# Softmax row sums taken from the value product by a column of ones, and a variance step moved from the vector to the scalar engine

## The edit

The values in SBUF get a 129th column of ones, so that the value product also gives the row sums, in column 128 of its output in PSUM. The exponentials no longer accumulate. DVE takes the reciprocal of the sums where they lie in PSUM, and a second DVE instruction multiplies it by the gate; both now wait for the value product. ACT's copy of the transposed probabilities no longer multiplies by the gate. The variance plus eps of chunks 3 to 7 moves from DVE to ACT. Each load of values now lands in pieces of 128 elements with a gap of one. POOL writes eps and the ones at the start. (Left out of the diff: the same banks named in another way.)

```diff
...
 
         x_sb = sb("x_sb", [P, CHUNKS, 2, D, 2])
         keys = sb("keys", [P, CHUNKS, ROWS])
-        values_sb = sb("values_sb", [P, CHUNKS, 2, 2, D])
+
+        values_sb = sb("values_sb", [P, CHUNKS, 2, 2, D + 1])
         x1 = sb("x1", [P, CHUNKS, 2, D, 2])
         y = sb("y", [P, CHUNKS, TILES, D])
 
...
         warm = sb("warm", [P, P], BF16)
         mask = sb("mask", [P, TILES, S], BF16)
         minus_half = sb("minus_half", [P, 2 * TILES])
+        eps = sb("eps", [P, 1])
         gates_in = sb("gates_in", [P, 2])
         gates = sb("gates", [P, 2])
         down_scale = sb("down_scale", [P, 1])
...
         xcT = sb("xcT", [P, 2, ROWS])
         rowmax = sb("rowmax", [P, CHUNKS, TILES])
         negmax = sb("negmax", [P, CHUNKS, TILES])
-        rowsum = sb("rowsum", [P, CHUNKS, TILES])
-        rrec = sb("rrec", [P, CHUNKS, TILES])
+        rrec = sb("rrec", [P, CHUNKS, 2, 2])
         probs = sb("probs", [P, 2, TILES, S])
         probsT = sb("probsT", [P, 2, 2, P])
 
...
 
         ps_t = psum("ps_t")
         ps_s = [psum(f"ps_s{i}") for i in range(2)]
-        ps_v = [[psum(f"ps_v{i}{u}") for u in range(2)] for i in range(2)]
+        ps_v = [stack.enter_context(nc.psum_tensor(f"ps_v{i}", [P, 2, 512], F32)) for i in range(2)]
         ps_x = psum("ps_x")
-        ps_g = [ps_x, ps_v[0][0], ps_v[0][1]]
+        ps_g = [ps_x[:], ps_v[0][:, 0], ps_v[0][:, 1]]
         ps_u = ps_s
-        ps_d = ps_v[1]
+        ps_d = [ps_v[1][:, 0], ps_v[1][:, 1], ps_t[:]]
+
+
+        def rowsum(c):
+            return ps_v[c % 2][:, :, 0:2 * (D + 1)].rearrange("p j (a e) -> p j a e", a=2)[:, :, :, D]
 
 
         def probsT_in_psum(c):
...
         bn1_done, vareps1_done, rstd1_done, xc_done = sem("bn1_done"), sem("vareps1_done"), sem("rstd1_done"), sem("xc_done")
         xT_in_psum, xT_copied = sem("xT_in_psum"), sem("xT_copied")
         scores_done, rowmax_done, negmax_done = sem("scores_done"), sem("rowmax_done"), sem("negmax_done")
-        probs_done, rrec_done = sem("probs_done"), sem("rrec_done")
+        probs_done, rsum_inverted, rrec_done = sem("probs_done"), sem("rsum_inverted"), sem("rrec_done")
+        ones_ready = sem("ones_ready")
         pT_in_psum, pT_copied, pv_done, x1_done = sem("pT_in_psum"), sem("pT_copied"), sem("pv_done"), sem("x1_done")
         bn2_done, moments2_done, rstd2_done, x1n_done = sem("bn2_done"), sem("moments2_done"), sem("rstd2_done"), sem("x1n_done")
         shift2_done, x1n_act_done = sem("shift2_done"), sem("x1n_act_done")
...
                 sp.dma_start(keys[:, c], keysT[c]).then_inc(keys_loaded[c], 16)
 
             def load_values(c):
-                sp.dma_start(values_sb[:, c].rearrange("p g h d -> p (g h d)"), vals[c]).then_inc(values_loaded[c], 16)
+                sp.dma_start(values_sb[:, c, :, :, 0:D], vals[c].rearrange("p (g h d) -> p g h d", g=2, h=2)).then_inc(values_loaded[c], 16)
 
             load_x(0)
             load_x(1)
...
             def values(c):
                 pe.wait_ge(pT_copied, c + 1)
                 pe.wait_ge(values_loaded[c], 16)
+                if c == 0:
+                    pe.wait_ge(ones_ready, 1)
                 if c >= 2:
                     pe.wait_ge(x1_done, c - 1)
                 for g in range(2):
                     for u, half in ((0, 0), (1, 1), (0, 1), (1, 0)):
                         rows = slice(64 * u, 64 * u + 64)
-                        mm = pe.matmul(ps_v[c % 2][u][64 * half:64 * half + 64, g * P:(g + 1) * P],
+                        mm = pe.matmul(ps_v[c % 2][64 * half:64 * half + 64, u, g * (D + 1):(g + 1) * (D + 1)],
                                        probsT[rows, c % 2, g, 64 * half:64 * half + 64], values_sb[rows, c, g, half, :],
                                        start=True, stop=True, skip_group_check=True)
                 mm.then_inc(pv_done, 1)
...
                 for t in range(TILES):
                     i = c * TILES + t
                     op = act.activation(probs[:, c % 2, t, :], ps_s[c % 2][:, t * S:(t + 1) * S], ACT.Exp, scale=rstd1[:, i:i + 1],
-                                        bias=negmax[:, c, t:t + 1], accum_out=rowsum[:, c, t:t + 1])
+                                        bias=negmax[:, c, t:t + 1])
                 op.then_inc(probs_done, 1)
 
             def copy_probsT(c):
                 act.wait_ge(pT_in_psum, c + 1)
                 if c >= 2:
                     act.wait_ge(pv_done, c - 1)
-                act.activation(probsT[:, c % 2].rearrange("p g q -> p (g q)"), probsT_in_psum(c),
-                               ACT.Copy, scale=gates[:, 0:1]).then_inc(pT_copied, 1)
+                act.copy(probsT[:, c % 2].rearrange("p g q -> p (g q)"), probsT_in_psum(c)).then_inc(pT_copied, 1)
+
+            def vareps_of_x(c):
+                i = slice(c * TILES, (c + 1) * TILES)
+                act.wait_ge(bn1_done, c)
+                act.activation(vareps1[:, i], mean_m2_1[:, i, 2], ACT.Identity, scale=1.0 / D, bias=eps[:]).then_inc(vareps1_done, 1)
 
             def high_part(c):
                 act.wait_ge(x1T_in_psum, c + 1)
...
                 op.then_inc(x1n_act_done, 1)
 
             def tanh_of_gates():
+                act.wait_ge(ones_ready, 1)
                 act.wait_ge(g_loaded, 16)
                 act.activation(gates[:], gates_in[:], ACT.Tanh).then_inc(gates_ready, 1)
                 act.wait_ge(gates_ready, 1)
...
                     tanh_of_gates()
                 if s + 2 < CHUNKS:
                     copy_xcT(s + 2)
+                if s + 3 < CHUNKS:
+                    vareps_of_x(s + 3)
                 copy_probsT(s)
             high_part(0)
             exponentials(LAST)
...
                     dve.tensor_tensor(xc[:, c].rearrange("p (a j) d -> p a j d", j=2), x_sb[:, c].rearrange("p a d j -> p a j d"), mean1(c),
                                       ALU.subtract).then_inc(xc_done, 1)
 
-            def vareps_of_x(c):
-                i = slice(c * TILES, (c + 1) * TILES)
-                dve.wait_ge(bn1_done, c)
-                dve.tensor_scalar(vareps1[:, i], mean_m2_1[:, i, 2], 1.0 / D, EPS, ALU.mult, ALU.add).then_inc(vareps1_done, 1)
-
             def row_maximum(c):
                 dve.wait_ge(scores_done, c + 1)
                 dve.tensor_reduce(rowmax[:, c], ps_s[c % 2][:, 0:TILES * S].rearrange("p (t s) -> p t s", t=TILES),
                                   AX_X, ALU.max, negate=True).then_inc(rowmax_done, 1)
 
+
             def row_reciprocal(c):
-                dve.wait_ge(probs_done, c + 1)
-                dve.reciprocal(rrec[:, c], rowsum[:, c]).then_inc(rrec_done, 1)
+                dve.wait_ge(pv_done, c + 1)
+                dve.reciprocal(rowsum(c), rowsum(c)).then_inc(rsum_inverted, 1)
+                dve.wait_ge(rsum_inverted, c + 1)
+                dve.tensor_scalar(rrec[:, c], rowsum(c), gates[:, 0:1], None, ALU.mult).then_inc(rrec_done, 1)
 
             def residual1(c):
-                dve.wait_ge(pv_done, c + 1)
                 dve.wait_ge(rrec_done, c + 1)
                 for a in range(2):
                     for j in range(2):
-                        t = 2 * a + j
-                        op = dve.scalar_tensor_tensor(out=x1[:, c, a, :, j], in0=ps_v[c % 2][j][:, a * P:(a + 1) * P],
-                                                      scalar=rrec[:, c, t:t + 1], in1=x_sb[:, c, a, :, j],
+                        op = dve.scalar_tensor_tensor(out=x1[:, c, a, :, j], in0=ps_v[c % 2][:, j, a * (D + 1):a * (D + 1) + D],
+                                                      scalar=rrec[:, c, j, a:a + 1], in1=x_sb[:, c, a, :, j],
                                                       op0=ALU.mult, op1=ALU.add)
                 op.then_inc(x1_done, 1)
 
...
             bn_stats1(2)
             for s in range(CHUNKS):
                 row_maximum(s)
-                if s >= 2:
-                    row_reciprocal(s - 2)
+                if s == 2:
+                    dve.wait_ge(gates_ready, 2)
                 if s + 3 < CHUNKS:
                     bn_stats1(s + 3)
                 elif s < LAST:
                     bn_stats2(s + 3 - CHUNKS)
                     moments2(s + 3 - CHUNKS)
                 if s >= 2:
+                    row_reciprocal(s - 2)
                     residual1(s - 2)
-                if s + 3 < CHUNKS:
-                    vareps_of_x(s + 3)
             low_part(0)
             row_reciprocal(LAST - 1)
             residual1(LAST - 1)
...
             moments2(2)
             row_reciprocal(LAST)
             residual1(LAST)
-            dve.wait_ge(gates_ready, 2)
             for n in range(UNITS):
                 c, k = n // HID, n % HID
                 up_times(n)
...
                 pool.tensor_tensor(hT_lo[:, m % 4], hidden(n), hT_hi[:, m % 4], ALU.subtract).then_inc(h_lo_done, 1)
 
             pool.wait_ge(pool_setup, 4)
+            pool.memset(eps[:], EPS)
```

(11 more changed lines are left out.)

## The program it belongs to

```python
x = x + tanh(g_xattn[0]) * attention(layernorm(x), ctx, ctx)      # scores * 128 ** -0.5, lower triangle, softmax
h = silu(n @ (w_gate / 127).T) * (n @ (w_up / 127).T)             # n = layernorm(x), eps = 1e-5
x = x + tanh(g_ffn[0]) * (h @ (w_down / 127).T)
```

## Where the time went without the edit

| what | before |
|---|---|
| median of 3 runs | 76.02 us |
| the profiled execution | 76.49 us, span 74.3 us |
| granted clock of PE | 1.00 |
| busy: PE, DVE, ACT, POOL | 65.9, 56.7, 52.2, 56.5 us |
| 14 to 18 us: PE, DVE, ACT, POOL busy of 4.00 | 3.80, 4.00, 3.96, 3.57 us |
| 34 to 38 us: PE, DVE, ACT, POOL busy of 4.00 | 4.00, 3.96, 2.89, 3.63 us |
| loads of values | 8 of 256.0 KB, 7.3 us from issue to landing |
| moved by DMA from 14 to 18 us | 387 GB/s |

### One profiled run, no edit

One profiled execution on the slowest core, in us unless ns is written; L12 is line 12 of the kernel. 1 busy time (PEld: TensorE's weight loads), 2 busy tenths in 40 slices (PEclk: granted clock), 3 DMA queues, 4 the chain that ended last, 5 costly groups with the idle time before them and its releaser, 6 DMA issues.

```text
span 74.3 us, 1971 instructions
## 1 busy us (share of the span) xinstructions
PE 65.9 (89%) x682; PEld 46.6 (63%) x682; DVE 56.7 (76%) x153; ACT 52.2 (70%) x141; POOL 56.5 (76%) x89
## 2 busy tenths in 40 slices
PE   4999689989998786999989989999999999999850
PEld 4998557666565552526746757658567677576740
DVE  1297663999999979899999599598694784973750
ACT  6003599999989977997588489587695896768000
POOL 5479698877979899999899959959969966186200
PEclk9999999999999999999999999999999999999999
DMA  0899999999950000000000400301103003012034
GB/s 12 286 261 245 377 405 401 386 388 386 386 189 10 4 9 0 0 0 0 0 0 0 150 0 0 141 0 69 72 0 141 9 0 141 0 56 89 0 141 141
DMA packets 5337, 9.10 MB, mean 122 GB/s; under 512 B 720, under 2 KB 1360, under 8 KB 5328
## 3 DMA queue, kind: packets, MB, share of 16 engines
q1 hardware_dynamic: 5328, 8.98, 34.3%
HBM read 6.88 MB, written 2.10 MB: 121 GB/s over the span
## 4 chain that ended last, share of the span: by engine, by line
PE 55%; ACT 19%; DVE 11%; issue 8%; POOLq 2%; POOL 2%; ACTq 0%
PE ps_v L319 13%; ACT probs L377 13%; PE ps_x L203 7%; PE ps_s L272 4%; PE ps_s L273 4%; PE ps_t L218 4%; PE ps_s L242 3%; PE ps_t L268 3%; PE ps_v L272 3%; PE ps_v L273 3%; PE ps_x L272 3%; DVE x1T_lo L505 3%; PE ps_s L233 2%; ACT xcT L369 2%; DVE hT L514 2%
## 5 line engine op out<-in xcount | busy, mean ns | idle before, releaser
L655 POOL TENSOR_TENSOR hT_lo<-hT,hT_hi 128x512 f16<-128x512 f32 x14 | 16.2, 1160 | 6.0 <-ACT hT_hi L405 5.9
L514 DVE TENSOR_TENSOR hT<-act_g,ps_s 128x512 f32<-128x512 f32 x16 | 10.8, 682 | 6.3 <-ACT act_g L396 6.3
L396 ACT ACTIVATE act_g<-ps_v 128x512 f32<-128x512 f32 x16 | 9.5, 600 | 7.5 <-PE ps_v L273 7.5
L377 ACT ACTIVATE probs<-ps_s,negmax,rstd 128x64 f32<-128x64 f32 x32 | 12.5, 407 | 0.0
L637 POOL TENSOR_SCALAR x1n<-x,negmean,rstd 128x128 f32<-128x128 f32 x22 | 9.7, 454 | 0.2
L486 DVE SCALAR_TENSOR_TENSOR x<-ps_v,rrec,x_sb 128x128 f32<-128x128 f32 x32 | 8.9, 341 | 0.5 <-PE ps_v L254 0.3
L272 PE MATMUL ps_s<-x1T_hi,wu 128*128 128x512 f16 x24 | 9.1, 380 | 0.2 <-DVE hT_whole L514 0.2
L273 PE MATMUL ps_s<-x1T_lo,wu 128*128 128x512 f16 x24 | 9.1, 379 | 0.0
L405 ACT CAST hT_hi<-hT 128x512 f16<-128x512 f32 x14 | 8.5, 610 | 0.5 <-DVE hT L514 0.5
L369 ACT ACTIVATE xcT<-ps_t 128x512 f32<-128x512 f32 x8 | 4.8, 604 | 5.6 <-PE ps_t L218 5.6
L319 PE MATMUL ps_v<-wd_half,hT_hi 128*128 128x128 f16 x58 | 8.1, 219 | 0.6 <-POOL hT_lo L655 0.6
(11 more groups left out here) (73 smaller groups left out, 150.9 us busy)
## 6 DMA issues: line engine op xcount, KB each, us to landing
x_sb<-in_x SPq DMA_DIRECT2D x8, 256.0 KB, 5.3
keys<-in_keysT SPq DMA_DIRECT2D x8, 256.0 KB, 6.0
values_sb<-in_vals SPq DMA_DIRECT2D x8, 256.0 KB, 7.3
out_y<-y SPq DMA_DIRECT2D x7, 256.0 KB, 2.0
out_y<-y SPq DMA_DIRECT2D x2, 128.0 KB, 1.7
wg_int<-in_w_gate SPq DMA_DIRECT2D x1, 192.0 KB, 9.1
wu_int<-in_w_up SPq DMA_DIRECT2D x1, 192.0 KB, 9.1
wd_int<-in_w_down SPq DMA_DIRECT2D x1, 192.0 KB, 9.0
```

What stands on the lines that cost most here:

```text
L377: op = act.activation(probs[:, c % 2, t, :], ps_s[c % 2][:, t * S:(t + 1) * S], ACT.Exp, scale=rstd1[:, i:i + 1], bias=negmax[:, c, t:t + ...
L396: act.activation(act_g[:, n % 3], ps_g[n % 3][:], ACT.Silu, scale=GATE_SCALE).then_inc(silu_done, 1)
L514: dve.tensor_tensor(hidden(n), act_g[:, n % 3], ps_u[n % 2][:], ALU.mult).then_inc(h_done, 1)
L655: pool.tensor_tensor(hT_lo[:, m % 4], hidden(n), hT_hi[:, m % 4], ALU.subtract).then_inc(h_lo_done, 1)
```

## Timing with the edit

Change in run time: +1.2%.

The changed kernel takes 77.03 us (median of 4 runs, 76.41 to 77.41) against 76.0 us (4 runs, 75.95 to 76.12): a ratio of 1.0119 (95% interval 1.0065 to 1.0172), slower by 1.2%. Repeated in a later session its median is 76.83 us over 12 runs (75.85 to 78.32) against 76.16 us; since ratios leave out runs more than 1.5% above their kernel's fastest, five of these 12 drop out of its ratio of 1.0042 (0.9996 to 1.0088), and the seven others have a median of 76.57 us against 76.12 us before. So the repeat by itself is not clear of noise; the first session is.

What follows compares the result with a forecast made beforehand. DVE's list of work was taken to set when PE gets its steady load. Terms of 2.4 - 1.6 - 0.3 - 0.38 gave about +0.1 us, plus 0.1 us for two risks: 76.2 us, range 75.3 to 77.1 us.

Steps and rivals of the forecast that it cites:

- the terms on DVE: DVE's list of work: 2.4 us added by reciprocal and gate product, 1.6 us removed with the variance step.
- the sum: Work added and removed before the feed-forward layer: 2.4 - 1.6 - 0.3 - 0.38, about +0.1 us.
- reciprocal, wait, gate product and wait: Added on DVE in every chunk: 0.46 to 0.5 us, 2.4 us more over seven chunks.
- removed variance step: Taken off DVE: 0.53 us between starts in a full stage, three of five in such stages, 1.6 us saved.
- the term for the loads: Value loads landing in four pieces, x of chunks 5 to 7 queued behind: 0.1 us together with the gate product's risk.
- a second one: Risk on DVE that the small gate product may wait for POOL; shares 0.1 us with the loads' risk.
- ACT's gain: Accumulator reads removed on ACT: 0.4 us a chunk; DVE's steady stages start some 0.3 us earlier, later ACT gains slack.
- ACT's ring: In attention on ACT: exponentials of a chunk, transposes and copy back, about 2.55 us a stage.

## Review

### Why the change was slower, and what the prediction had right

**The main cause.** The loads of values now land in pieces of 512 bytes, and x of chunks 5 to 7, which queues behind them, reaches DVE late; and DVE, whose list sets when the feed-forward layer begins, no longer has any slack to absorb that. Both halves were shown. The pieces alone, in the old kernel, cost almost nothing: 76.18 against 76.08 us, although DVE waited 1.4 us for x. The whole change with x on time costs almost nothing either: 76.19 us with the values loaded in whole runs, 76.28 us with the pieces kept and the values issued one step later, against 76.07 us. The two together are slower by 1.0 us (77.03 against 76.0 us) and in a repeat, on another chip than the two with x on time, by 0.7 us (76.83 against 76.16 us). How x comes late is in the profile: for chunk 7, SyncE issued its load at 10.63 instead of 9.83 us, because a load in pieces took it mostly 0.55 to 0.62 us to issue instead of 0.43 us and the load of keys behind it was longer too; then the load took 7.5 instead of 6.8 us to land.

**The direction was right, the terms on DVE were sized well, and the sum had some luck.** The prediction forecast slower, at 76.2 us in a range of 75.3 to 77.1 us, and the measured 77.03 us lies near its upper end. It added up DVE's work: reciprocal, wait, gate product and wait at 0.46 to 0.5 us measured 0.47 us (16.10 to 16.57 us). The removed variance step was put at 0.53 us in each of three stages; of that, 0.11 us a stage is left as a gain, since a stage went from 2.61 to 2.50 us. With x on time, the statistics of chunk 7 begin at 17.62 and 17.64 instead of 18.38 us, and the list from there to the first product of the feed-forward layer takes 14.29 and 14.23 instead of 13.77 us: most of what is won early is given back. The prediction's sum was +0.1 us, and with x on time the kernel comes out 0.1 to 0.2 us above before (76.19 and 76.28 against 76.07 us). That they agree so closely is luck in part. The span, in which all of the sum's terms lie, is 0.4 to 0.6 us longer with x on time (medians of 74.35 and 74.5 against 73.9 us); the time outside the span, of which the prediction says nothing, is 0.35 us shorter (1.8 us in every run, against 2.1 to 2.2 us).

**The step that failed is the term for the loads.** The prediction named the risk that x queues behind the pieces, and gave it 0.1 us together with a second one. It measured about 0.6 us: the repeated changed kernel's 76.83 us less the 76.19 and 76.28 us with x on time (0.64 and 0.55 us; 0.45 and 0.51 us when the longest runs are left out, as the ratios do: 76.57 less 76.12 and 76.06 us). That the time still fell into the range is owed to the range's width. The prediction reckoned with the queue alone; that SyncE takes longer to issue the pieces, which made x of chunk 7 0.80 us later before it was queued, was no part of it. The rate from 14 to 18 us fell from 387 to 344 GB/s. If the values are a third of the bytes in that stretch and the rest moved as before, three equal parts take 3/344 in all and the two others 2/387 of it, which leaves some 280 GB/s for the pieces (an estimate from these two rates). The Trainium skill, on the page "DMA: Bandwidth & Descriptors", section "Specifications", gives 512 bytes as the smallest transfer at line rate; the trace does not agree here, as loads in pieces of just that size, at 516 bytes' distance in SBUF, lowered the rate by 11%. Whether the size or the distance costs it, no run separates.

**Why the same lateness was free before.** The variance step on DVE ended only as POOL's centring did, at a cost of 0.53 us between starts in a full stage. That wait was slack in disguise: when x came late, in the old kernel with the pieces alone, DVE began the step later, some 0.2 us before POOL was done instead of 0.6 us, and it cost 0.12 to 0.13 us. By moving the step to ACT the change removed wait and slack at once, and put two small instructions in their place that always take their 0.47 us. The Trainium skill tells of such a wait on the page "SBUF — State Buffer", section "SBUF: two separate sides": a pair of ports that GpSimd and certain instructions of VectorE hold by turns, each for a whole instruction. The trace agrees as far as it shows it: the step ended at 18.05 us, the centring at 18.02 us.

**The second new instruction is no such waiter.** The prediction feared that the gate product might wait for POOL too. It measured 0.22 us in each of its eight rows in the changed kernel's profile, with POOL busy beside it.

**ACT's gain had no taker.** Without the accumulator's reads a chunk's four exponentials take 1.17 instead of 1.52 us from the first to what follows (8.36 to 9.53 us, before 8.71 to 10.23 us), but ACT was not the engine that sets the end. With only the variance moved and the accumulator kept, ACT's ring held the stage at 2.59 us and the kernel took 76.44 us.

**The clock was a side cost and not the cause.** In the profiled run of the changed kernel TensorE was idle for 1.73 us before the first gate product, then was granted 1.2 instead of 2.4 GHz for most of 28 to 32 us (0.55, 0.50, 0.50 and 0.74 in its four microseconds), and DVE waited 0.9 us for the product of chunk 7. That explains most of this one profile's delay (0.98 of the 1.26 us by which DVE's first feed-forward product was late) and not the times: with the idle time filled and the clock at 1.00 the kernel took 76.88 us, a profile of the unaltered change at 1.00 had the same span of 75.6 us, and with x on time an execution with a granted clock of 0.62 from 30 to 34 us took 76.11 us. It does cost something where it falls. A mean granted clock of 0.98 stood in 3 of the 16 runs of the changed kernel (77.41, 78.19 and 78.32 us, the longest of their sessions) and in 7 of the 24 with x on time; in the 13 and 17 others the medians are 76.81 and 76.06 us, so 0.7 us remain without it. What makes it fall stays open: TensorE was idle as long, for 1.74 and 1.66 us, in two profiles whose clock stayed at 1.00.

What stays open besides: how late x is differs from run to run (0.4 and 1.3 us of waits in two profiles of the same kernel), and with it the time, 75.85 to 78.32 us; what decides it was not tried.

### What to carry to other kernels

When the layout of one tensor in SBUF is padded, look at what its loads become and at which other load queues behind them, and issue first what the busiest engine needs first. A wait on the engine that sets the end can be the slack that hides a late transfer: after filling it with work, ask what it had absorbed. And when a profile shows a striking loss, such as a lower clock, see whether a second profile of the same kernel has the same span without it.

### What the runs showed of the hardware that was not expected

- Loads of 256 KB in pieces of 512 bytes at 516 bytes' distance lowered the rate of the full queues from 387 to 344 GB/s; runs of 2,064 bytes moved at 389 GB/s.
- SyncE mostly took 0.55 to 0.62 us to issue a load in four pieces per partition, against mostly 0.43 us for one in whole runs, so that later loads of other tensors were issued later too (x of chunk 7 at 10.63 instead of 9.83 us).
- TensorE's granted clock fell to 1.2 GHz beside an idle time of 1.73 and 1.75 us in two profiles, and stayed at 2.4 GHz beside one of 1.74 and 1.66 us in two others; the length of this idle time alone did not decide it.
- A value product that reads its columns with a stride of four 4-byte elements took 1.13 us for 16 records, with a stride of one 0.67 us.
- The time outside the span differs by program: 2.1 to 2.2 us before, 1.8 us with the change, 1.8 to 3.0 us in four runs with 20 more products in the program of TensorE. Spans alone do not rank kernels; what makes this difference the trace does not show.
